# Four heads' entropies as TensorE products, zero products ahead of each push, three masks ahead of a flag's load, and the folded weights later

## What was changed

- Weights: the products that fold weight matrices together ran ahead of the first convolution of block 0, and one copy brought them to SBUF. Now 7 keep-warm products stand there in place of 2; one folded matrix is made inside the scan, the others in block 0's tail.
- TensorE's first 7 keep-warm products read a constant instead of waiting for a memset.
- Pushes: before each head's push, TensorE adds 0 to 5 products of zeros onto that head's bank, from the moment its `max` is done. Six of the 21 `above` pairs move from ACT to GpSimd, and their `neg_top` (for the four outside the first round) falls away. The V projection moves from the second round into the first. The first `max` reads PSUM ahead of the copy.
- Entropies: GpSimd weights 4 heads instead of 2, VectorE 4 instead of 6. The products for GpSimd's heads hold `rZ` as the weight and the weighted rows as the moving side, after all pushes; ACT sums their columns.
- Gate: `gate_sums` comes behind the last maxima instead of ahead of the late ones; fewer VectorE steps from the sigmoid to the threshold; the test for too large a `keep` moves to ACT. Three masks run before the flag's load, the other 13 behind it.

The diff, cut to its core:

```diff
-POOL_HEADS = 2
-ENT_AFTER = (4, 5)
...
+POOL_HEADS = 4
...
+FILL = ((5, 5, 5, 5, 0, 1, 1), (2, 2, 2, 2, 2, 2, 2), (2, 2, 2, 2, 2, 2, 1))
+COPY_ORDER = (1, 0, 2, 3, 4, 5, 6, 7)
+POOL_ABOVE = ((0, 2), (0, 5), (1, 1), (1, 3), (1, 5), (2, 1))
+V_AFTER = (3, 3, 4, 4, 5, 6)
...
+AHEAD = 3
...
+        def above_on_pool(pool, n):
+
+            r, k = POOL_ABOVE[n]
+            h = ORDER[k]
+            last = 7 * r + 7
+            pool.wait_ge(AT["best"], best_count(r, k))
+            if n > 0:
+                pool.wait_ge(AT["above_pool"], n)
+            for i, t in enumerate(tiles_of(h)):
+                pool.tensor_scalar(clip[:, i, :], attn[:, t, :], HIGHEST, top[:, t, last:last + 1], ALU.min,
+                                   ALU.max).then_inc(AT["clip"], 1)
+            if n >= 2:
+                r2, k2 = POOL_ABOVE[n - 2]
+                pool.wait_ge(AT["pushed"], QT * (PEELED * r2 + k2 + 1))
+            pool.wait_ge(AT["clip"], QT * (n + 1))
+            pool.tensor_tensor(above_pool[:, n % 2], clip[:], top[:, QT * h:QT * h + QT, last:last + 1].to_broadcast([P, QT, L]),
+                               ALU.subtract).then_inc(AT["above_pool"], 1)
...
+            for n in range(len(POOL_ABOVE)):
+                above_on_pool(pool, n)
             for k in range(POOL_HEADS):
                 entropy_pool(pool, k)
...
             spread_group(pe, s, 1, 2, C_BANK[2])
             pe.wait_ge(m["copied"], nth(s, "copied", 2))
             spread_group(pe, s, 1, 3, C_BANK[3])
-            keep_warm(pe, MAMBA_BANK["dt"], 4)
+            if s == 0:
+                combine_pe(pe)
+            else:
+                keep_warm(pe, MAMBA_BANK["dt"], 4)
...
         def combine_pe(pe):
 
-            at = MAMBA_BANK["combined"]
-            pe.wait_ge(loaded["mid"], 16)
-            pe.matmul(psum[:, at, 0:64], W["woutT"], W["cent16"], start=True, stop=True)
+            pe.matmul(psum[:, MAMBA_BANK["combined"], 0:64], W["woutT"], W["cent16"], start=True, stop=True).then_inc(combined_ps, 1)
+
+        def combine_mlp_pe(pe):
+
             for k in range(2):
-                pe.matmul(psum[:, at, 64 + 64 * k:128 + 64 * k], W[("fc2aT", "fc2bT")[k]], W["w_mix"], start=True, stop=True)
-            pe.matmul(psum[:, at, 192:192 + P], W["l2_wx_dt"], W["l2_wdt"], start=True, stop=True)
+                ins = pe.matmul(psum[:, FM_BANK, 64 * k:64 * k + 64], W[("fc2aT", "fc2bT")[k]], W["w_mix"], start=True, stop=True)
+            ins.then_inc(combined_ps, 1)
             for k in range(2):
-                ins = pe.matmul(psum[:, at, 192 + P + k:193 + P + k], W[("fc1a", "fc1b")[k]], W["b_norm1"], start=True, stop=True)
+                ins = pe.matmul(psum[:, FC1_B_BANK, k:k + 1], W[("fc1a", "fc1b")[k]], W["b_norm1"], start=True, stop=True)
             ins.then_inc(combined_ps, 1)
...
             pe.matmul(bank(1, 64), W["mean16"], sq[:], start=True, stop=True).then_inc(LN["b"]["var"], 1)
-            keep_warm(pe, 5, 5)
+            combine_mlp_pe(pe)
+            keep_warm(pe, 5, 1)
             pe.wait_ge(LN["b"]["norm"], 1)
             for k in range(2):
                 pe.matmul(bank(2 + k), W[("fc1a", "fc1b")[k]], norm[:], start=True, stop=True).then_inc(fc1_ps, 1)
-            keep_warm(pe, 5, 2)
+            pe.matmul(bank(0, P, P), W["l2_wx_dt"], W["l2_wdt"], start=True, stop=True).then_inc(combined_ps, 1)
+            pe.wait_ge(combined_sb, 2)
             for k in range(2):
                 pe.wait_ge(gelu, k + 1)
                 ins = pe.matmul(bank(4, 64), fm[k], hid[:, k, :], start=False, stop=(k == 1))
...
         def push_pe(pe, r, k):
 
             h = ORDER[k]
+            pe.wait_ge(AT["best"], best_count(r, k))
+            if r == 0:
+                pe.wait_ge(AT["scores"], COPY_ORDER.index(k) + 1)
+            for _ in range(FILL[r][k]):
+                pe.matmul(bank(SCORE_BANK[h], P, 512), zeros[:, 0:P], zeros[:], start=False, stop=True, skip_group_check=True)
             for t in range(QT):
...
+                if (r, k) in POOL_ABOVE:
+                    m = POOL_ABOVE.index((r, k))
+                    pe.wait_ge(AT["above_pool"], m + 1)
+                    source = above_pool[:, m % 2, t, :]
+                else:
+                    pe.wait_ge(AT["above"], QT * (len(by_act(r, k)) - 1) + t + 1)
+                    source = above[:, n % RING, :]
+                pe.matmul(psum[:, SCORE_BANK[h], L * t:L * t + L], push[:], source, start=False,
+                          stop=True, skip_group_check=True).then_inc(AT["pushed"], 1)
...
         def entropy_pe(pe, k):
 
             h = ORDER[k]
             pe.wait_ge(AT["weighted"], k + 1)
             for n, t in enumerate(tiles_of(h)):
-                for c in range(QT):
-                    ins = pe.matmul(psum[:, ENT_BANK, ENT.start + h:ENT.start + h + 1], weighted[:, QT * k + n, P * c:P * c + P], rZ[:, t:t + 1],
-                                    start=(k == 0 and n == 0 and c == 0), stop=(k == POOL_HEADS - 1 and n == QT - 1 and c == QT - 1))
+                ins = pe.matmul(psum[STRIP * k:STRIP * k + STRIP, ENT_BANK, 0:L], rZ[:, t:t + 1].to_broadcast([P, STRIP]),
+                                weighted[:, QT * k + n, :], start=(n == 0), stop=(n == QT - 1), skip_group_check=True)
             if k == POOL_HEADS - 1:
                 ins.then_inc(AT["ent_ps"], 1)
...
             ins.then_inc(AT["ent_all"], 1)
+            keep_warm(pe, WARM_BANK, 3)
             pe.wait_ge(AT["gate_hid"], 1)
...
+            for _ in range(7):
+                pe.matmul(bank(5, P, 512), ones[:, 0:P], ones, start=True, stop=True)
             pe.wait_ge(const["zeros"], 1)
-            keep_warm(pe, 5, 7)
...
             pe.matmul(bank(1, 64), W["mean64"], sq[:], start=True, stop=True).then_inc(LN["a"]["var"], 1)
-            keep_warm(pe, 5, 2)
-            combine_pe(pe)
+            keep_warm(pe, 5, 7)
             mamba_in_pe(pe, 0)
             mamba_scan_pe(pe, 0)
             tail_pe(pe)
...
             for k in range(PEELED):
                 push_pe(pe, 0, k)
-            pe.wait_ge(AT["scores"], HEADS)
+                if k == V_AFTER[0]:
+                    pe.wait_ge(AT["scores"], HEADS)
+                for step in range(TAP_STEPS):
+                    if V_AFTER[step] == k:
+                        ins = project(pe, bank(V_BANK, 64), slice(P, 192), step)
+                        if step == TAP_STEPS - 1:
+                            ins.then_inc(AT["v_ps"], 1)
             for k in range(PEELED):
                 push_pe(pe, 1, k)
-                if k < TAP_STEPS:
...
+            for k in range(PEELED):
+                push_pe(pe, 2, k)
+            pe.wait_ge(AT["values"], 1)
+            for k in range(POOL_HEADS):
+                entropy_pe(pe, k)
+            pe.wait_ge(AT["best"], TILES * 3 + QT)
+            keep_warm(pe, WARM_BANK, 4)
             gate_pe(pe)
+            keep_warm(pe, WARM_BANK, 8)
             pe.wait_ge(AT["best"], TILES * 4)
-            keep_warm(pe, WARM_BANK, 14)
+            keep_warm(pe, WARM_BANK, 9)
...
+            if s == 0:
+                act.wait_ge(combined_ps, 1)
+                act.copy(wout_c, psum[:, MAMBA_BANK["combined"], 0:64]).then_inc(combined_sb, 1)
...
-            act.wait_ge(AT["scores_ps"], k + 1)
+            act.wait_ge(AT["scores_ps"], max(k, 1) + 1)
+            if k == 0:
+                act.wait_ge(AT["best"], QT)
...
-            act.activation(pairs_of(ent_sum_sb[:], BY_POOL), pairs_of(psum[:, ENT_BANK, ENT], BY_POOL), ACT.Copy,
-                           scale=-1.0).then_inc(AT["ent_sum"], 1)
+            act.activation(abs_v[:], psum[:, ENT_BANK, 0:L], ACT.Copy, scale=-1.0, accum_out=ent_col[:]).then_inc(AT["ent_sum"], 1)
+            act.wait_ge(AT["ent_sum"], 1)
+            act.activation(pairs_of(ent_sum_sb[:], BY_POOL), W["ident"][:, 0:P:STRIP].rearrange("p (r g) -> p g r", g=2),
+                           ACT.Identity, scale=ent_col[:]).then_inc(AT["ent_sum"], 1)
             act.wait_ge(AT["ent_all"], 1)
             act.activation(gate_hid[:], psum[0:16, ENT_BANK, ENT_ALL], ACT.Relu, bias=W["g1b"], scale=W["g1w"]).then_inc(AT["gate_hid"], 1)
-            act.wait_ge(AT["gate_lin"], 1)
-            act.activation(gexp[:], gsum[:], ACT.Exp, scale=-1.0).then_inc(AT["gate_exp"], 1)
+            act.wait_ge(AT["gate_dve"], 1)
+            act.activation(gexp[:], gsum[:], ACT.Exp, scale=-1.0).then_inc(AT["gate_act"], 1)
+            act.wait_ge(AT["gate_dve"], 2)
+            act.activation(above_top[:], keep[:], ACT.Relu, bias=over_col[:], scale=OVER_SCALE, accum_out=over[:]).then_inc(AT["gate_act"], 1)
...
-                dve.tensor_scalar(neg_top[:, 0:2, span], top[:, span, 0:8:7].rearrange("p t k -> p k t"), -1.0, None,
-                                  ALU.mult).then_inc(AT["neg"], 1)
+                dve.tensor_reduce(neg_top[:, 0:2, span], top[:, span, 0:8:7].rearrange("p t k -> p k t").unsqueeze(3), AX.X, ALU.max,
```

(104 more changed lines are left out.)

60 lines of the change are left out of this document (19 added, 41 removed).

## The computation

```python
# block 0: a state-space scan (Mamba) on four chunks of 16 channels, then an MLP and a 1x1 convolution
yn = layernorm(mamba(layernorm(x)), g_norm1, b_norm1)
yn = gelu(yn @ W_fc1.T + b_fc1) @ W_fc2.T + b_fc2
y = silu(batchnorm(einsum(yn + skip_scale * xs, W_out)))

# block 1: attention, 8 heads, 256 x 256 scores a head; only the best `keep` scores of a row count
attn = einsum("bhnd,bhmd->bhnm", q, k) * scale
prob = softmax(attn)
entropy = -(prob * log(clip(prob, 1e-12))).sum(-1).mean(-1)          # one number a head
ratio = sigmoid(relu(entropy[..., None] @ g1_w.T + g1_b) @ g2_w.T + g2_b)[..., 0] * 0.9 + 0.1
keep = clip(ceil(ratio * n), 1, n)
kth = sort(attn, descending)[keep - 1]
out = softmax(where(attn >= kth, attn, -inf)) @ v                    # then a projection

# block 2: a second scan of 128 channels; block 3: squeeze and excitation on a wavelet mean
```

## Where the time went without the edit

| | before |
|---|---|
| median of 3 runs | 144.12 us (143.78 to 145.32) |
| the profiled execution: its own time, span of its slowest core | 144.19 us, 142.4 us |
| busy, in that span: PE, DVE, ACT, POOL | 116.9, 97.3, 85.5, 37.7 us |
| granted TensorE clock, 62 to 74 us and 80 to 94 us | 0.50 of full |
| chain of waits: the first score copy on ACT, then the first `max` on DVE | 55.29 us for 0.57 us, 55.89 us |
| chain of waits: a negation on DVE (`neg_top`, rounds 2 and 3) | 0.17 us |
| chain of waits: V projection products inside the second round, each pair | 1.04 us (0.98 to 1.05) |

### Its profile

The page is one execution under the profiler, slowest core; times in us unless marked ns, Lnnn a source line. Parts: engine busy times, 40 slices in busy tenths (PEclk is TensorE's granted clock), DMA queues, the critical chain, the costliest instruction groups (busy, mean ns, idle before and its releaser), DMA issues.

```text
span 142.4 us, 1838 instructions; the slowest of 8 cores (137.7 to 142.4 us)
## 1 busy us (share of the span) xinstructions
PE 116.9 (82%) x567; PEld 67.2 (47%) x567; DVE 97.3 (68%) x270; ACT 85.5 (60%) x193; POOL 37.7 (26%) x71
## 2 busy tenths in 40 slices
PE   6999999798989897466996589399989998987730
PEld 2318578464833458211232168335654674665320
DVE  1313167999927317899968998959925189999561
ACT  3036577799929615899999990403640579893000
POOL 1197000068899850000009200000001000670010
PEclk9999999999999999965559555559999999999975
DMA  3999000000000000000000000000000000000000
GB/s 78 227 310 240 18 0 0 5 2 0 0 5 0 0 0 0 5 0 0 0 0 0 0 2 2 0 0 2 5 0 0 5 0 0 0 0 0 0 0 18
DMA packets 762, 3.29 MB, mean 23 GB/s; under 512 B 112, under 2 KB 176, under 8 KB 624
## 3 DMA queue, kind: packets, MB, share of 16 engines
q1 hardware_dynamic: 752, 3.18, 8.3%
HBM read 3.11 MB, written 0.07 MB: 22 GB/s over the span
## 4 chain that ended last, share of the span: by engine, by line
PE 38%; DVE 24%; ACT 17%; issue 12%; POOL 4%; DVEq 2%; POOLq 0%; ACTq 0%
DVE top L1057 6%; PE psum L396 5%; POOL read_all L295 4%; DVE read_all L1091 3%; ACT decay L782 3%; PE psum L476 3%; DVE state_all L986 3%; PE psum L565 3%; PE psum L622 3%; PE psum L443 3%; ACT above L848 3%; PE psum L586 3%; PE psum L560 2%; ACT attn L828 2%; PE psum L415 2%
## 5 line engine op out<-in xcount | busy, mean ns | idle before, releaser
L396 PE MATMUL psum<-zeros 128*128 128x512 bf16 x81 | 24.8, 446 | 3.2 <-DVE top L1057 2.0
L586 PE MATMUL psum<-above,push 128*128 128x256 bf16 x42 | 14.0, 362 | 7.6 <-ACT above L848 7.4
L848 ACT ACTIVATE above<-attn,neg_top 128x256 bf16<-128x256 f32 x42 | 18.7, 519 | 0.6 <-DVE neg_top L1031 0.6
L476 PE MATMUL psum<-read_all,table_mid 128*128 128x256 f32 x64 | 16.0, 389 | 1.5 <-DVE read_all L991 1.4
L1057 DVE MAX8 top<-psum 128x8 f32<-128x256 f32 x42 | 15.2, 420 | 2.0 <-PE psum L586 2.0
L396 PEld LDWEIGHTS psum<-zeros 128*128 128x128 bf16 x81 | 7.8, 108 | 14.3 <-issue 6.6
L782 ACT ACTIVATE decay<-minus_dt,rate 128x255 f32<-128x255 f32 x32 | 13.8, 499 | 1.1 <-DVE minus_dt L980 1.0
L284 POOL TENSOR_TENSOR gn_rs<-gn_var,neg_half 64x1 f32<-64x1 f32 x4 | 2.2, 554 | 44.4 <-DVE gn_var L953 44.4
L476 PEld LDWEIGHTS psum<-read_all,table_mid 128*128 128x128 f32 x64 | 11.3, 189 | 5.0 <-DVE read_all L991 2.6
L586 PEld LDWEIGHTS psum<-above,push 128*128 128x128 bf16 x42 | 4.3, 111 | 19.0 <-ACT above L848 16.7
L290 POOL TENSOR_TENSOR state_all<-dtu,b_copy 128x1024 f32<-128x1024 f32 x2 | 4.7, 2362 | 27.3 <-ACT b_copy L789 27.3
(11 more groups left out here) (251 smaller groups left out, 241.9 us busy)
## 6 DMA issues: line engine op xcount, KB each, us to landing
table_late<-in_late SPq DMA_DIRECT2D x1, 1200.0 KB, 11.5
table_mid<-in_mid SPq DMA_DIRECT2D x1, 749.5 KB, 7.6
table_early<-in_early SPq DMA_DIRECT2D x1, 401.0 KB, 5.8
rows<-in_rows SPq DMA_DIRECT2D x1, 352.0 KB, 12.4
rows<-in_rows SPq DMA_DIRECT2D x1, 208.0 KB, 12.4
table_first<-in_first SPq DMA_DIRECT2D x1, 128.5 KB, 2.7
out<-out_sb SPq DMA_DIRECT2D x1, 64.0 KB, 2.0
```

What stands on the lines that cost most here:

```text
L396: pe.matmul(bank(k, P, 512), zeros[:, 0:P], zeros[:], start=True, stop=True)
L476: ins = pe.matmul(bank(MAMBA_BANK["y"]), W["ident"], read[g][:, j, :], start=False, stop=(g == NCH - 1 and j == PER - 1))
L586: ins = pe.matmul(psum[:, SCORE_BANK[h], L * t:L * t + L], push[:], above[:, n % RING, :], start=False, stop=True, skip_group_check=True)
L848: act.activation(above[:, n % RING, :], attn[:, t, :], ACT.Relu, bias=neg_top[:, 1 + r, t:t + 1]).then_inc(AT["above"], 1)
```

## A guess before measuring

VectorE was taken to set the attention block's pace, with ScalarE and half-clocked TensorE full where it is not busy. Gains of 7.9 us, less 0.6 for sigmoid and GpSimd's chain, gave 136.8 us, likely 133.5 to 140.5.

## Measured

New time over old: 0.9706, so faster.

The changed kernel takes 139.99 us in the median of four runs (139.81 to 140.32) and the kernel before 143.99 us (143.78 to 145.32). The ratio is 0.9706 with a 95% interval of 0.9644 to 0.9768: 4.0 us, 3%, faster.

What follows compares the result with a forecast made beforehand.

Steps and rivals of the forecast that it cites:

- the front: Before block 0's first convolution: shorter zero products start it 0.6 us earlier, about 1 us more if the clock has risen.
- the entropy rows: Attention block: VectorE loses 4 of 12 entropy rows, which cost 5.0 us together; 1.7 us saved.
- the waits for pushes: Attention block: VectorE's maxima wait 2.0 us for TensorE's pushes; all of it was to go.
- The projection's move: Second round of pushes: the projection leaving it was one reason given for the 2.0 us of push waits going.
- the first maximum: Start of the attention block's maxima: it no longer waits for a copy of 0.57 us; 0.5 us saved.
- gate and flag: End of the attention block: shorter gate, 0.3 us, and flag load hidden by masks, 1.2 us; 1.5 us together.
- a shorter gate: Gate of the attention block: two steps fewer, 0.3 us saved.
- the hidden load of the flag: Behind the gate: three masks run during the flag's load and hide it, 1.2 us saved.
- the small loss foreseen: Around the gate: 0.6 us taken off for the sigmoid, no longer covered by maxima, and GpSimd's longer chain.
- The way to the other side: Attention block: clock stays 0.50 despite zeros, fills make TensorE add some 8 us, about 146 us; slower by over 1%: 0.06.
- the four negations: Attention block: four negations of 0.17 us each go, 0.6 us saved.
- ScalarE's twelve outputs: Attention block: ScalarE loses twelve outputs, one reason given for the 2.0 us of push waits going.

## Looking back

### Why the time fell by 4.0 us and not by 7.3

The prediction was 136.8 us, range 133.5 to 140.5; 139.99 lies in it, near its upper end. The direction was right and several terms were not. What the times and spans show of the change as a whole: the kernel is faster because TensorE reaches its full clock earlier at the start (at about 13 us instead of 21 on the slowest cores) and keeps it during most of the rounds of maxima (1.00 from 54 to 76 us, where it was 0.50 from 62 to 74), and because VectorE's chain at the gate has fewer steps and less idle time. Cut at the same events, the slowest core gains 3.7 us up to the end of the first scan and 3.3 us in the attention block, and loses 2.5 us in between. Point by point:

- **Missed altogether: block 0's tail, +2.5 us.** The prediction counted the folding of weights only where it left. Most of the products came to the tail, in place of six of its seven zero products ahead of the second MLP product; nearly all of them move 64 columns or 1 where the zeros move 512, and the granted clock then fell to 0.50, the lower of its two levels, from about 40 to 47 us on the slowest core. Each zero product there takes 0.43 us instead of 0.22, and the tail 13.0 us instead of 10.5. With three more zero products around them the tail took 11.4 us at clock 1.00, and on a core where the clock stayed up with the changed tail as it is, 10.97: the clock costs about 2.1 us, and the last 0.4 is VectorE, whose 2.3 us cast for block 2 stands behind the copies of the folded weights and holds up the sum that closes block 0. The Trainium skill, "TensorE: Matmul & The Clock Gate", section "Part 1: The HAM clock gate", says the clock is set by how busy the array has been lately and takes one of two levels, 1.2 and 2.4 GHz; the trace agrees in the two levels, with 0.43 and 0.22 us for the same 512-column product. It adds that TensorE can lose the clock while the profile calls it busy: in the 2 us before the fall it was busy for 1.78 us, about 1.05 of them with the folding products.
- **Undersized: the front.** The prediction gave 0.6 us for the earlier convolution and 1 us for a clock that has risen by then. The convolution starts 1.5 us earlier on the slowest core, and the scan is 2.2 us shorter, since its first products ran at the half clock until about 21 us before. With all folding put back at the front, in place of five of its seven zero products, these two stretches took 4.4 us more. This is the gain of the slowest core: six of the eight cores started the convolution by 11.23 us before the change too, and in the mean of all cores the scan ends 1.8 us earlier.
- **Mostly wrong: the entropy rows, 1.7 us forecast, at most 0.8 measured.** With two of the four heads' rows back on VectorE the stretch from the query mask to the first attention mask grew by 0.2 to 0.4 us, and the kernel's time, 139.37 us (139.04 to 140.54) against 139.99, shows no loss at all. The time that VectorE saves in its row of work it loses to GpSimd's product: one operation is held for about 1 us (`floor` 1.03 us instead of 0.17, or on five of eight cores an entropy row 1.57 instead of 0.48). With the rows back, 0.36 us of idle time behind them is gone as well, but not by the rows: it is also gone where the folding alone was moved, and the kernel before had it. Apart from it the four rows are worth 0.5 to 0.8 us. The Trainium skill, "SBUF — State Buffer", section "SBUF: two separate sides", names a port pair that VectorE and GpSimd share and that one of them holds for a whole instruction, against VectorE operations with two SBUF inputs or in a fast mode; the trace agrees for the entropy row, whose two inputs lie in SBUF, and the maxima beside the same GpSimd products keep their 0.42 us.
- **Wrong in part: the waits for pushes, 2.0 us forecast as gone.** They fell to 1.2 us. The fills help: without them the kernel took 141.52 us, 1.5 us more, and VectorE waited 2.5 us. The projection's move, which the prediction held for a help, harms: with it back in the second round the kernel took 138.49 us, 1.5 us less, and no wait for a push was left. Of this, 1.0 to 1.3 us lie ahead of the first attention mask and 0.35 behind it, where the clock stays up and the zero products ahead of the first transposition are done in time. In the first round TensorE has no room beside fills of five products a head; in the second, with the clock up, it has.
- **Right: the first maximum,** 0.6 us earlier after the query mask (0.5 forecast).
- **Right in sum by luck: gate and flag,** 1.25 us against 1.5 forecast (0.3 for a shorter gate, 1.2 for the hidden load of the flag). The gate's chain on VectorE, from the sigmoid's first step to the threshold, lost three steps and not two, and 0.9 us. The flag's load gave only 0.3: the 1.2 us of idle time ahead of the first mask went, but the first transposition, which needs the flag, now comes 1.75 us behind the first mask instead of 0.96. It waits for three masks instead of two (0.4 us), and then for zero products ahead of it in TensorE's line, which run at a clock of 0.50 from about 88 to 91 us (0.35). The 0.28 us that VectorE now waits for the sigmoid is the small loss foreseen.
- **The way to the other side did not come.** Fills with the clock still at 0.50 would have made TensorE the limit; the clock was 1.00 from 54 to 76 us on the slowest core.

In the attention block, by the spans, 0.6 us of the first maximum, 0.7 of waits for pushes, 1.25 of gate and flag, and 0.8 of the entropy rows on this core (1.6 of rows less 0.9 of the held `floor`) make up the 3.3 us. For the four negations (0.6 forecast) and ScalarE's twelve outputs that went to GpSimd nothing is left over; neither was measured alone. The fills' 1.5 us and the projection's 1.5 us of loss are inside these figures.

What stays open: which part of the move sped up the front, the folding gone or the zero products in its place; what the 0.4 us of idle time behind the entropy rows is; and why, with the tail mended, the clock falls at the score products on some cores and not on others. With the three added zero products three of eight cores lost 3 us or more there and the time was 142.74 us; with all folding inside the scan the kernel took 136.31 and 137.74 us in its two best executions and up to 141.85 in others, and in the profiled one of 138.22 us two of eight cores lost 3 us there.

### What to carry to other kernels

A product that is moved takes its share of TensorE's activity with it: look at the granted clock of the stretch that receives it, not only at whether TensorE has room there. Work taken off the busiest engine is worth its time only if the engine that gets it doesn't hold up the first one's next operations, and a fill of idle time is no longer free once real work is moved into the same stretch. When the metric is the slowest of several cores, cut every core's span at the same events; one core alone hides both the front's spread and a clock that falls on three cores of eight. And a sum of terms that comes out right is checked term by term: here 0.3 + 1.2 stood for 0.9 + 0.3.

### What the runs showed of the hardware

- Three more 512-column zero products made a stretch 1.6 us shorter (13.0 to 11.4 us), since the clock stayed at 1.00.
- In the same program the clock falls on most cores and not on all: with block 0's tail as changed, one core of the kernel without fills took 10.97 us for it, two cores of the kernel with two entropies back 10.97 and 11.46, and all others of the four kernels with this tail 12.70 to 13.08.
- The first products of a launch take 0.43 us for 512 columns, with a granted clock of 1.00 in the windows' column; the later ones take 0.22. At the start, the column doesn't show the speed, and durations do.
- An 8-element VectorE operation took 1.03 us beside a GpSimd product of 1.26 us, and 0.17 us without it.
- VectorE stood idle for 0.43 us, with no wait in the profile, between two operations of 8 elements; in kernels that differ only in other places the same spot shows 0.07.
